# A reordered lead-in and an earlier fourth tile in a transformer block on eight NeuronCores

## The edit

Five things move, and the arithmetic stays but for where values are kept. (1) The lead-in of tiles O0, C0, C1: each has its own buffer for the normed rows and for x^T, taken from memory that is free then (`hid`, `RT`, `xt`); x^T and xt_hi are both copied straight from PSUM by ScalarE, xt_lo is subtracted from PSUM by VectorE; norms, turns, logits and the first three splits have a new order, with one more warming matmul and four small ones inside. (2) Chunk 0's first gate is done on 384 columns like all others, in place of three passes of 128. (3) The fourth tile is normed at stamp 0.5, turned at 0.9, and routed at 1.5 to 4.75; its input is loaded after the second weight piece, not after the fourth. GpSimd's clearing of `kt` is tied to that norm and moves with it. (4) The routing of the fourth tile and of the second FFN reads the logits in PSUM instead of a copy; the wide routing writes R4 directly. (5) The splits from the fifth on get stamps 0.38 apart, starting at 0.9, in place of stamps tied to each chunk's first use.

```diff
@@ -80,7 +80,7 @@
 LAST_OF = {(layer, t): n for n, (layer, t, j) in enumerate(UNITS)}
 FIRST_OF = {(layer, t): n for n, (layer, t, j) in reversed(list(enumerate(UNITS)))}
 
-IDLE = 9
+IDLE, IDLE_TOO = 10, 4
 
 
 HURRIED = (LAST_OF[1, C1], LAST_OF[1, O1], N_UNITS - 1)
...
@@ -107,6 +107,7 @@
 ATTEND = {O0: (20.25, 0.072, 1.1, 0.079), O1: (26.3, 0.085, 0.85, 0.097)}
 TAIL = {O0: (0.04, 0.45, 0.57, 0.84, 1.25), O1: (0.12, 0.31, 0.58, 1.14, 1.26)}
 ROUTE = (-0.1, -0.05, 0.01)
+SPLITS = 0.38
 
 
 def project(t):
...
@@ -149,16 +150,15 @@
 
 def weave():
 
-    lead = [("stats", "1", O0), ("stats", "1", C0), ("norm", "1", O0), ("stats", "1", C1), ("turn", "1", O0), ("norm", "1", C0),
-            ("logit", "1", O0), ("split", 0), ("turn", "1", C0), ("norm", "1", C1), ("logit", "1", C0), ("split", 1),
-            ("turn", "1", C1), ("logit", "1", C1), ("split", 2), ("top", "1", WIDE)]
+    lead = [("stats", "1", O0), ("stats", "1", C0), ("norm", "1", O0), ("stats", "1", C1), ("turn", "1", O0), ("idle", 0),
+            ("norm", "1", C0), ("logit", "1", O0), ("norm", "1", C1), ("turn", "1", C0), ("split", 0), ("turn", "1", C1),
+            ("logit", "1", C0), ("logit", "1", C1), ("split", 1), ("split", 2), ("top", "1", WIDE)]
     out = [(-1 + n / 100, s) for n, s in enumerate(lead)]
-    out += [(0.3, ("weights", "1", WIDE)), (0.8, ("rt",))]
-    out += prepare(1, O1, [6.75, 7.5, 7.75, 8.5, 9.5, 9.75])
-
-    times = [base(NS * j + at - 2.5) for j in range(WIDE_J) for at in (0, 1, 2, 2, 3, 4)]
-    times += [base(UNITS.index((1, O0, j))) - 3.2 + (j - WIDE_J) * 0.7 + i / 2 for j in range(WIDE_J, NJ) for i in range(PIECES)]
-    out += [(max(at, 0.05 + n / 100), ("split", 3 + n)) for n, at in enumerate(sorted(times)[3:])]
+    out += [(0.2, ("weights", "1", WIDE))]
+    out += [(0.3, ("split", 3)), (0.8, ("rt",))]
+    out += prepare(1, O1, [-0.5, 0.5, 0.9, 1.5, 4, 4.75])
+
+    out += [(0.9 + SPLITS * n, ("split", STAGES + n)) for n in range(N_CHUNK_PIECES - STAGES)]
     out += [(14.5, ("split", N_PIECES - 3)), (15.5, ("split", N_PIECES - 2))]
     for t in range(TILES):
         out += project(t)
...
@@ -450,6 +450,17 @@
         def queries(half):
             return roped[:, KV + C // 2 * half:KV + C // 2 * (half + 1)].rearrange("p (g r d) -> p g r d", r=HG, d=HD)
 
+        lead_rows = {O0: hid[:, 0, 0:C], C0: hid[:, 0, C:2 * C], C1: hid[:, 1, 0:C]}
+        lead_xt = {O0: xt[:], C0: RT[:, 0:CK * P], C1: hid[:, 1, C:2 * C]}
+
+        def rows_of(step):
+
+            return lead_rows[step[2]] if step[1] == "1" and step[2] in WIDE else rows[:]
+
+        def xt_of(step):
+
+            return lead_xt[step[2]] if step[1] == "1" and step[2] in WIDE else xt[:]
+
         def rows_free(eng, step):
 
             before = ROWS[step] - 1
...
@@ -469,7 +480,8 @@
                 sp.dma_start(X[:, t, :], x[t]).then_inc(x_in[t], 16)
             for p in range(STAGES):
                 load_piece(p)
-            sp.dma_start(X[:, O1, :], x[O1]).then_inc(x_in[O1], 16)
+                if p == 1:
+                    sp.dma_start(X[:, O1, :], x[O1]).then_inc(x_in[O1], 16)
             sp.dma_start(proj_in[:], w_proj).then_inc(proj_staged, 16)
             for step in ORDER:
                 if step[0] == "split" and step[1] + STAGES < N_PIECES - 1:
...
@@ -517,11 +529,11 @@
                     pe.wait_ge(*is_split(PIECES * j + GU_PIECE[-1]))
                 return three(dst[:], [tile_parts(t)[c]], [(gu_hi[:, j, part, c, :], gu_lo[:, j, part, c, :])], c == 0, c == CK - 1)
 
-            def wide_gate_or_up(n, part, dst, tiles):
+            def wide_gate_or_up(n, part, dst):
 
                 j, jj = divmod(n, NS)
-                cols, into = slice(jj * P, (jj + 1) * P), dst[:, tiles.start * P:tiles.stop * P]
-                into = into.rearrange("p (t q) -> p t q", q=P)
+                tiles, cols = slice(C0, O0 + 1), slice(jj * P, (jj + 1) * P)
+                into = dst[:, 0:WN].rearrange("p (t q) -> p t q", q=P)
                 for c in range(CK):
                     cut_c = slice(c * P, (c + 1) * P)
                     x_hi, x_lo = xt_hi[:, tiles, cut_c], xt_lo[:, tiles, cut_c]
...
@@ -561,23 +573,23 @@
                     wait(pe, taken[FILL[step][1]], FILL[step][0])
                     if FILL[step] == (0, BANKS - 1):
                         pe.wait_ge(added, NTH["add", 1, C1])
-                if name == "gate" and at[0] < NW:
+                if name == "idle":
+                    for n in range(IDLE_TOO):
+                        nc.tensor.matmul(g_ps[:, 0:P], blank[:, 0:P], blank[:, 0:P], start=True, stop=True)
+                elif name == "gate" and at[0] < NW:
                     n, = at
                     wait(pe, gated, n)
                     pe.wait_ge(*is_split(PIECES * (n // NS) + GU_PIECE[n % NS]))
                     if n == 0:
 
-                        for t in (O0, C0, C1):
-                            pe.wait_ge(xt_lo_done, WHOLE["turn", "1", t])
-                            last = wide_gate_or_up(n, 0, g_ps, slice(t, t + 1))
-                        last.then_inc(g_full, 1)
-                    else:
-                        wide_gate_or_up(n, 0, g_ps, slice(C0, O0 + 1)).then_inc(g_full, 1)
+                        for t in WIDE:
+                            pe.wait_ge(*is_taken(("turn", "1", t)))
+                    wide_gate_or_up(n, 0, g_ps).then_inc(g_full, 1)
                 elif name == "up" and at[0] < NW:
                     n, = at
 
                     wait(pe, h_lo_done, n - 1)
-                    wide_gate_or_up(n, 1, wide_u[n % 2], slice(C0, O0 + 1)).then_inc(u_full, 1)
+                    wide_gate_or_up(n, 1, wide_u[n % 2]).then_inc(u_full, 1)
                 elif name == "down" and at[0] < NW:
                     n, = at
                     pe.wait_ge(h_lo_done, n + 1)
...
@@ -590,18 +602,18 @@
                     last.then_inc(full, 1)
                 elif turned_wide(step):
                     t = at[1]
-                    pe.wait_ge(*is_taken(("turn", *at)))
+                    pe.wait_ge(xt_done, WHOLE["turn", *at])
                     if NTH[step] == 1:
                         pe.wait_ge(gate_in, 16)
                     for c in range(CK):
-                        last = nc.tensor.matmul(routed[:, 0, WIDE.index(t), :], xt[:, c * P:(c + 1) * P], gate[:, c, :],
+                        last = nc.tensor.matmul(routed[:, 0, WIDE.index(t), :], xt_of(step)[:, c * P:(c + 1) * P], gate[:, c, :],
                                                 start=(c == 0), stop=(c == CK - 1))
                     last.then_inc(routable, 1)
                 elif name == "begin gate":
                     n, = at
                     layer, t, j = UNITS[n]
                     if j == 0:
-                        pe.wait_ge(xt_lo_done, WHOLE["turn", str(layer), t])
+                        pe.wait_ge(*is_taken(("turn", str(layer), t)))
                     wait(pe, gated, n)
                     gate_or_up(n, 0, g_ps, 0)
                 elif name == "gate":
...
@@ -639,9 +651,9 @@
                     down(at[0], range(NS // 2, NS)).then_inc(down_done, 1)
                 elif name == "turn":
                     pe.wait_ge(rows_done, ROWS[("back", at[1], 1) if at[0] == "y" else ("norm", *at)])
-                    turns(dst, [rows[:, c * P:(c + 1) * P] for c in range(CK)]).then_inc(full, 1)
+                    turns(dst, [rows_of(step)[:, c * P:(c + 1) * P] for c in range(CK)]).then_inc(full, 1)
                 elif name == "logit":
-                    pe.wait_ge(*is_taken(("turn", *at)))
+                    pe.wait_ge(xt_done, WHOLE["turn", *at])
                     if NTH[step] == 1:
                         pe.wait_ge(gate_in, 16)
                     for c in range(CK):
...
@@ -763,11 +775,9 @@
                     copy(h_hi[:, n % 2, :], t_ps[:]).then_inc(h_hi_done, 1)
                 elif step in WHOLE:
 
-                    wait(act, xt_lo_done, WHOLE[step] - 1)
                     act.wait_ge(*is_filled(step))
-                    copy(xt[:], src[:, 0:CK * P]).then_inc(free, 1)
-                    act.wait_ge(*is_taken(step))
-                    copy(xt_hi[:, at[1], :], xt[:]).then_inc(xt_hi_done, 1)
+                    copy(xt_of(step), src[:, 0:CK * P]).then_inc(xt_done, 1)
+                    copy(xt_hi[:, at[1], :], src[:, 0:CK * P]).then_inc(xt_hi_done, 1)
                 elif name == "turn":
                     act.wait_ge(*is_filled(step))
                     copy(xt_hi[:, at[1], :], src[:, 0:CK * P]).then_inc(xt_hi_done, 1)
...
@@ -912,18 +922,13 @@
                     w, t = at
                     s = NTH["stats", w, t] % 2
                     dve.wait_ge(rstd_done, NTH["stats", w, t])
-                    rows_free(dve, step)
-                    v.tensor_scalar(rows[:], X[:, t, :], mv[:, s, 0:1], rstd[:, s:s + 1],
+                    if w != "1" or t not in WIDE:
+                        rows_free(dve, step)
```

(40 more changed lines are left out.)

## What the kernel has to compute

```python
x = x + 0.5 * ffn(layernorm(x), gate_w, Wg, Wu, Wd)
x = x + attn(layernorm(x), Wq, Wk, Wv, Wproj)       # 16 query heads, 4 key heads, causal, rotary
x = x + 0.5 * ffn(layernorm(x), gate_w, Wg, Wu, Wd)

def ffn(h, gate_w, Wg, Wu, Wd):                     # E=32 experts, I=96 wide each, H=256
    probs = softmax(h @ gate_w.T)
    top_vals, top_idx = top_k(probs, 8)
    routing = zeros.at[top_idx].set(top_vals / top_vals.sum())
    g = einsum('th,eih->eti', h, Wg)                # every expert for every token
    u = einsum('th,eih->eti', h, Wu)
    out = einsum('eti,ehi->eth', silu(g) * u, Wd)
    return einsum('te,eth->th', routing, out)
```

## Where the time went without the edit

| What | Value |
|---|---|
| time, median of 3 | 266.52 us (265.97 to 267.57) |
| the profiled execution's own time | 266.5 us |
| its span (slowest core, core 0) | 264.6 us (cores: 261.4 to 264.6) |
| PE busy | 231.1 us, 87% |
| DVE busy | 169.9 us, 64% |
| ACT busy | 117.0 us, 44% |
| POOL busy | 78.0 us, 29% |
| chain that ended last | PE 57%, DVE 22%, issue 7%, ACT 6%, DMA 2%, POOL 2% |
| DMA | 11.72 MB, mean 44 GB/s |
| mean granted TensorE clock | 0.967 to 0.993 by core |

### One profiled run, no edit

The page is one execution under the profiler, slowest core; times in us unless marked ns, Lnnn a source line. Parts: engine busy times, 40 slices in busy tenths (PEclk is TensorE's granted clock), DMA queues, the critical chain, the costliest instruction groups (busy, mean ns, idle before and its releaser), DMA issues.

```text
span 264.6 us, 3813 instructions; the slowest of 8 cores (261.4 to 264.6 us)
## 1 busy us (share of the span) xinstructions
PE 231.1 (87%) x1296; PEld 190.9 (72%) x1296; DVE 169.9 (64%) x409; ACT 117.0 (44%) x246; POOL 78.0 (29%) x75
## 2 busy tenths in 40 slices
PE   6598999889797999988779888987788998799995
PEld 2397999889686878975567567865545666688885
DVE  3437766866875466666986667576887575454441
ACT  2444654444662233436169922125187963221310
POOL 6425756737224421312110022121010011022130
PEclk9999999979999999999999999999999999799999
DMA  5622644534660000000000010000000000000000
GB/s 123 214 79 81 134 139 129 117 81 127 176 205 30 0 4 0 4 28 2 0 1 4 0 40 0 2 0 0 0 4 0 0 4 0 0 0 22 0 0 22
DMA packets 7075, 11.72 MB, mean 44 GB/s; under 512 B 912, under 2 KB 2192, under 8 KB 7056
## 3 DMA queue, kind: packets, MB, share of 16 engines
q1 hardware_dynamic: 6768, 11.34, 15.7%
q10 hardware_dynamic: 288, 0.13, 0.2%
HBM read 11.21 MB, written 0.26 MB: 43 GB/s over the span
## 4 chain that ended last, share of the span: by engine, by line
PE 57%; DVE 22%; issue 7%; ACT 6%; DMA 2%; POOL 2%; DVEq 2%; POOLq 1%; SPq 0%; ACTq 0%
PE acc L550 3%; PE acc L552 3%; PE acc L551 3%; PE g_ps L504 3%; DVE bank L1011 3%; PE g_ps L506 3%; PE g_ps L505 3%; DVE rows L916 3%; PE u_ps L504 2%; DMA stage<-in_w 2%; PE g_ps L529 2%; PE u_ps L506 2%; PE bank L497 2%; PE u_ps L505 2%; PE g_ps L530 2%
## 5 line engine op out<-in xcount | busy, mean ns | idle before, releaser
L1078 POOL TENSOR_TENSOR hid<-hid,R 128x512 f32<-128x512 f32 x24 | 31.9, 1330 | 122.6 <-DVE hid L870 115.1
L750 ACT ACTIVATE hid<-g_ps 128x512 f32<-128x512 f32 (+1 forms) x40 | 22.2, 555 | 69.5 <-PE g_ps L506 48.4
L870 DVE SCALAR_TENSOR_TENSOR hid<-hid,g_ps 128x512 f32<-128x512 f32 (+1 forms) x40 | 25.2, 631 | 24.7 <-ACT hid L750 24.7
L550 PE MATMUL acc<-wd_hi,h_hi 128*128 128x256 f32 x96 | 28.0, 292 | 0.0
L551 PE MATMUL acc<-wd_lo,h_hi 128*128 128x256 f32 x96 | 27.0, 282 | 0.0
L552 PE MATMUL acc<-wd_hi,h_lo 128*128 128x256 f32 x96 | 26.9, 280 | 0.0
L1069 POOL TENSOR_TENSOR gu_lo<-stage,gu_hi 128x512 fp32r<-128x512 f32 x16 | 20.7, 1303 | 9.5 <-ACT gu_hi L729 9.4
L1069 POOL TENSOR_TENSOR wd_lo<-stage,wd_hi 128x512 fp32r<-128x512 f32 x12 | 15.6, 1298 | 23.3 <-ACT wd_hi L729 23.3
L853 DVE TENSOR_TENSOR h_lo<-t_ps,h_hi 128x512 fp32r<-128x512 f32 (+1 forms) x32 | 20.9, 652 | 2.1 <-ACT h_hi L729 1.9
L504 PE MATMUL g_ps<-gu_hi,xt_hi 128*128 128x512 f32 x48 | 20.4, 424 | 2.0 <-DVE gu_lo L853 1.6
L891 DVE TENSOR_TENSOR hid<-u_ps,hid 128x512 f32<-128x512 f32 x24 | 16.5, 686 | 8.0 <-POOL hid L1078 6.4
(11 more groups left out here) (217 smaller groups left out, 589.4 us busy)
## 6 DMA issues: line engine op xcount, KB each, us to landing
stage<-in_w SPq DMA_DIRECT2D x36, 256.0 KB, 2.9
X<-in_x SPq DMA_DIRECT2D x4, 128.0 KB, 3.7
stage<-in_qkv SPq DMA_DIRECT2D x2, 192.0 KB, 2.4
proj_in<-in_proj SPq DMA_DIRECT2D x1, 256.0 KB, 7.0
X<-in_mask SPq DMA_DIRECT2D x1, 256.0 KB, 2.4
out_y<-X SPq DMA_DIRECT2D x2, 128.0 KB, 2.2
X<-in_mask SPq DMA_DIRECT2D x1, 192.0 KB, 2.4
const<-in_const ACTq DMA_DIRECT2D x1, 96.5 KB, 3.1
```

The costliest lines, as they stand in the source:

```text
L550: nc.tensor.matmul(dst, h_hi[:, n % 2, cut_s], w_hi, start=(j == 0 and s == 0), stop=False)
L750: nc.scalar.activation(hid[:, n % 2, 0:cols], g_ps[:, 0:cols], ACT.Tanh, scale=0.5).then_inc(tanh_done, 1)
L870: v.scalar_tensor_tensor(h, h, 1.0, g_ps[:, 0:cols], ALU.add, ALU.mult).then_inc(gated, 1)
L1078: tt(h, h, R[:, t:t + 1, :].broadcast_to([P, IC, E]), ALU.mult).then_inc(weighted, 1)
```

## A guess before measuring

The prediction took TensorE and the chain that feeds it to bound the kernel. Lead-in 3.0, fourth tile 3.5, and routing and splits 0.7 summed to 7.2 us less, so 259.3 us, range 256.6 to 262.8.

## Measured

The edit saved 5.2% of the run time.

The changed kernel takes 253.09 us (252.07 to 253.46) against 267.02 us for the kernel before beside it: ratio 0.948, 95% interval 0.943 to 0.952, so 13.9 us less. I had forecast 259.3 us, in a range of 256.6 to 262.8. The 267.02 us are the median of four executions, the three of the table of before and one more. Every time and ratio here is taken over executions in the chip's faster state, which leaves out one of 269.7 us with the fourth tile late.

The account below looks back on a forecast made before the run.

Parts of the forecast that it names:

- The last wide units: From 65 to 70 us: routing moving away and splits spreading out give back 0.7 of 1.7 us.
- The fourth tile's norm: Norm of 2.96 us behind GpSimd's memset: TensorE dry about 2 us, then half clock worth 1.6; 3.5 us come back.
- the 2 us: At the fourth tile's norm: the time TensorE runs dry, about 2 us.
- The lead-in: Before the first down matmul: shorter first gate and earlier start, less about 1 us on VectorE; net 3.0 us.
- the 384-column gate: Chunk 0's first gate pass: six matmuls of 0.32 us, 1.9 us, instead of 18 taking 3.9; 2.0 us less.
- an earlier start: First gate pass, from about 14.5 us: starts at about 12.3, 2 us earlier.
- the first weight split: In the lead-in: comes last before the first gate, which then starts at about 12.3 us.
- The moved norm: In the lead-in: the fourth tile's norm and kt's clearing, now early, may hold VectorE for about 1 us.
- The strongest case for slower: Wide units: earlier subtractions put VectorE behind, TensorE stalls and its clock drops two or three times; 268 us; slower 0.04.

## Review

### Why the direction was right and the size was wrong

The kernel got 13.9 us faster where 7.2 us were forecast. Main cause of the outcome: TensorE's stalls in the first FFN went, and with them work done at half clock, in three stretches of similar weight: on the slowest core of the kernel before 4.8 us in the lead-in, 4.5 us at the fourth tile's norm, and 4.5 us in the last wide units and the two units behind them (4.0, 4.1 and 4.7 us averaged over the cores). A "split" below is the preparing of one weight piece: ScalarE copies its high part, GpSimd or VectorE subtracts the low part. In the changed kernel, undoing one part at a time cost 5.7 us for the evenly paced weight splits (258.8 us), 5.3 us for the early fourth tile (258.4 us), and 1.5 us for the 384-column first gate (254.6 us), against 253.1 us for the whole; by the ratios to the kernel before on each chip it is 6.5, 5.9 and 2.6 us. These parts overlap, and a sum of 12 to 15 us is not a proof that nothing is left; the new lead-in order, its own buffers, the warming matmuls and the routing that reads PSUM were not run by themselves.

1. **The last wide units: the step that failed.** The prediction read the stretch from 65 to 70 us, where TensorE was busy 3.33 of 5.00 us, and counted 0.7 us back from spreading the splits and moving the routing away, without a reason for that share of the 1.7 us idle there. It was 4.5 us, and that is 3.8 of the 6.7 us that were missing. Two errors are in it. First, the size of the loss: it goes on far behind 70 us. TensorE was without work for 3.57 us between 61.8 and 83.6 us (between 80 and 82 us it was busy for 0.38), and for 0.03 us in the same units afterwards. The plainest measure is the distance between the starts of ScalarE's tanh, of which each unit has one: before, units 13 to 17 followed at 4.72, 3.61, 3.60, 3.95 and 5.91 us, after at 3.18, 3.19, 3.19, 3.53 and 4.19, and it is 3.19 us in an undisturbed wide unit. Second, the cause: the prediction knew only "VectorE is full", and as its way to a slowdown even feared the new pacing. The runs showed three things. (a) Loads that come late: a stage buffer's next load is issued only when the low part of its last piece is done, so splits that stand close together ask for loads faster than these four buffers bring them. With the old stamps alone put back, three splits stand in each of units 13 and 14, one load took 5.29 us to land, ScalarE waited 5.9 us for loads between 50 and 80 us on the slowest core (3.6 us or more on every core), and the kernel took 258.8 us; with two splits in nearly every wide unit, as in the changed kernel, that wait is 0 to 0.7 us. (b) The place of a split in VectorE's list: four of them stood between a unit's tanh and the step that frees the gate's bank. Moving only these behind that step made the kernel before 1.5 us faster (ratio 0.9945, 0.992 to 0.997). In the changed kernel with the old stamps it shortened units 12 to 17 by 1.5 us too, from 22.1 to 20.6 us on average, though the kernel's time hardly moved (258.2 against 258.8 us), because five of its cores had lost 1.3 us in the first units, where they fell back to half clock. The 3.3 us that are left against the changed kernel's 17.3 go with the bunching; that late loads are the whole of them is read from the waits, and no run removed the lateness alone, say with a fifth stage buffer. (c) Routing of the fourth tile: put back late in the changed kernel, unit 13 took 4.47 us, and units 12 to 17 took 19.4 us instead of 17.3. With the old stamps, the same move changed nothing there (22.0 us late, 22.1 early; means of the eight cores in one execution each): it pays only once the splits are even.

2. **The fourth tile's norm: mechanism right, size low.** The prediction had the 2.96 us norm, TensorE dry for about 2 us and 1.6 us at half clock, 3.5 us in all; it was 4.5 us. Two cores of the kernel before had no drop of the clock there and still lost 3.0 us between units 10 and 12, and the others lost 4.5, so the standstill and what goes with it cost 3.0 and the half clock 1.5. The term that was too small is the 2 us, read from TensorE's gap alone, which is 2.1 us. Of the rest, 0.45 us lies between units 11 and 12, which took 3.64 us instead of 3.19 also where the norm took only 1.21 or 0.41 us: it goes with the fourth tile's other work at that place, not with the stall. What makes up the remaining 0.4 us stays open. The cause that was argued is now shown: with only GpSimd's memset of the buffer kt (1.8 us) moved elsewhere, the norm of the kernel before took 1.21 us instead of 2.96 (0.41 us is its time alone), the granted clock stayed at full (2.4 GHz) on all eight cores, and 2.5 us went from the kernel. And on one and the same kernel it took 2.95 us on a core where GpSimd was at work when it began, and 0.41 us on one where it found a gap. This is what the Trainium skill says under "SBUF — State Buffer", "Who interferes with whom": a tensor_scalar can enter a two-port mode that takes the port pair which VectorE shares with GpSimd, and whoever is second is blocked, not slowed. The traces agree (2.95 us against 0.41), and add that the wait went on over two GpSimd instructions that followed without a gap: 1.3 us of subtraction and 1.8 us of memset.

3. **The lead-in: right in kind, 1.8 us low.** The prediction had 2.0 us from the 384-column gate, 2.0 us from an earlier start, and 1.0 us lost to the norm moved in. The gate was sized well: six matmuls 0.32 us apart, 10.79 to 12.75 us and a little more, and undoing it moved unit 0's tanh by 2.0 us on core 0. The start was at 10.79 us on core 0 (10.5 to 11.7 over the cores), not 12.3: with the logits, the copies and the low parts reading PSUM side by side, the third tile's low part was done at about 10.4 us, and its logits on TensorE, 9.71 to 10.77 us, came last. The prediction expected the first weight split to come last; that held on core 5 alone, where it released the gate. The earlier start is 1.5 us of the miss. The moved norm waited 1.38 us on GpSimd, 1.0 us over the plain 0.41, as priced, but units 0 to 5 took only 0.55 us longer than before on core 0, and 0.5 us longer on average than with the fourth tile put back late. Why so little stays open; TensorE was still at half clock until 16.3 us.

4. **The strongest case for slower** (268 us, VectorE falls behind under earlier subtractions) did not come. VectorE is busy 9.02 of 10.00 us between 50 and 60 us in the changed kernel, more than the 4.41 of 5.00 that gave the warning, and TensorE has no gap there. Here a nearly full engine did no harm with its steps evenly placed.

What stays open: how much of the 4.7 us of the last wide units is late loads proper. Read off the versions side by side, with the fourth tile late the place of four splits is 1.2 us of them and even stamps are 2.6 us in all, and the routing's 2.1 us came only on top of even stamps. A gain taken alone can be lost again further on: of 3.3 us that the memset's move gained by unit 12 on the slowest core, 1.5 us went at unit 16 to loads; averaged over the cores it was 0.4 of 2.9 us.

### What to carry to other kernels

Measure a loss by the distance between one recurring step and the next (here the tanh of each unit), not by an engine's busy share in one stretch; where an undisturbed unit takes 3.19 us, the excess of the others is what an even schedule may give back. Where several limits lie close behind one another (the order in a list, the weight stream, an engine's other work), try the changes together too: moving the fourth tile's routing gave nothing in the last wide units while the splits kept their stamps, and 2.1 us once they were even. With a fixed number of stage buffers, place the steps that free them evenly, and keep a VectorE step that waits on GpSimd, as this tensor_scalar does, away from a run of GpSimd work without a gap.

### What was not expected of the hardware

- A 256 KB weight load takes 3.1 us from issue to landing in the median of the changed kernel, but 5.3 us where several were issued close together.
- The same standstill of TensorE cost its clock too on some cores and not on others: on six of eight cores of the kernel before 0.50 was granted for some 3 us behind a gap of 2.1 us, on two it was not, and the six took 1.5 us more from unit 10 to 12.
- TensorE's full clock came earlier with earlier work: the granted clock rose for good at 14.8 to 17.3 us on the eight cores of the changed kernel, at 19.3 to 21.8 us on five cores of the kernel before.
- A granted clock of 1.00 in the rows need not mean full rate: on the other three cores of the kernel before (0, 5 and 6) the rows show 1.00 all through the lead-in, yet their 384-column matmuls stood 0.32 us apart until 20.1 to 20.9 us and 0.17 to 0.18 us apart from then on. So the mean granted clocks of the two kernels can't be compared.
